# Last stage: the adapters' A arrives in squares of 32 and VectorE turns it, in place of TensorE and ScalarE

**Profile.** The page is one execution under the profiler, slowest core; times in us unless marked ns, Lnnn a source line. Parts: engine busy times, 40 slices in busy tenths (PEclk is TensorE's granted clock), DMA queues, the critical chain, the costliest instruction groups (busy, mean ns, idle before and its releaser), DMA issues.

```text
span 1698.3 us, 35146 instructions
## 1 busy us (share of the span) xinstructions
PE 1667.2 (98%) x12506; PEld 1485.5 (87%) x12506; DVE 844.9 (50%) x1650; ACT 669.3 (39%) x1277; POOL 382.3 (23%) x266
## 2 busy tenths in 40 slices
PE   7999999999999999999999999999999999999999
PEld 6999999988888888887888777788889999999998
DVE  6878788863333333345777767611112332333342
ACT  5676767662433334334554555312122121111110
POOL 0020303032121411233333433311212221111110
PEclk9999999999999999999999999999999999999999
DMA  8896867642232232334443333333436536333241
GB/s 277 268 286 214 244 213 241 224 160 101 99 123 99 102 109 99 111 99 139 126 148 119 111 112 137 111 139 140 156 131 140 143 103 125 97 108 116 89 123 51
DMA packets 176067, 243.46 MB, mean 143 GB/s; under 512 B 86492, under 2 KB 102876, under 8 KB 175460
## 3 DMA queue, kind: packets, MB, share of 16 engines
q1 hardware_dynamic: 175972, 242.15, 45.4%
HBM read 178.90 MB, written 63.20 MB: 143 GB/s over the span
## 4 chain that ended last, share of the span: by engine, by line
PE 94%; DMA 2%; ACT 1%; issue 1%; DVE 1%; SPq 0%; ACTq 0%; DVEq 0%
PE acc L810 56%; PE acc L668 14%; PE wps L810 7%; PE xps L926 2%; PE xps L647 2%; PE xps L795 2%; PE xps L909 2%; PE xps L784 2%; PE xps L740 2%; PE wps L715 2%; PE wps L647 1%; PE wps L657 1%; DMA cT_d<-cT_sb 1%; DMA x_in<-in_x 1%; PE xps L638 1%
## 5 line engine op out<-in xcount | busy, mean ns | idle before, releaser
L810 PE MATMUL acc<-w_hi,act_hi 128*128 128x512 f32 (+1 forms) x1280 | 499.4, 390 | 3.5 <-DVE c_sum L1191 1.4
L810 PE MATMUL acc<-w_lo,act_hi 128*128 128x512 f32 (+1 forms) x1280 | 488.8, 382 | 0.0
L810 PE MATMUL acc<-w_hi,act_lo 128*128 128x512 f32 (+1 forms) x1280 | 488.6, 382 | 0.0
L1445 POOL TENSOR_TENSOR act_lo<-act_raw,act_hi 128x1024 fp32r<-128x1024 f32 x91 | 229.7, 2524 | 775.7 <-ACT act_hi L1011 775.7
L668 PE MATMUL acc<-wc,x_st 128*128 x2048 | 306.6, 296 | 1.7 <-DVE wc L1162 1.1
L810 PEld LDWEIGHTS acc<-w_hi,act_hi 128*128 128x128 f32 x1280 | 241.2, 188 | 51.0 <-issue 6.2
L810 PEld LDWEIGHTS acc<-w_hi,act_lo 128*128 128x128 f32 x1280 | 241.0, 188 | 45.7
L810 PEld LDWEIGHTS acc<-w_lo,act_hi 128*128 128x128 f32 x1280 | 241.6, 189 | 42.1
L668 PEld LDWEIGHTS acc<-wc,x_st 128*128 128x128 f32 x2048 | 267.1, 188 | 7.8 <-issue 3.9
L1279 DVE TENSOR_SCALAR nat<-acc 128x512 f32<-128x512 f32 x64 | 44.3, 692 | 246.5 <-PE acc L810 246.5
L1439 POOL TENSOR_TENSOR c_sum<-c_sum,c_part 128x256 f32<-128x256 f32 x64 | 66.1, 1033 | 305.8 <-DVE c_sum L1191 305.8
(11 more groups left out here) (153 smaller groups left out, 2425.5 us busy)
## 6 DMA issues: line engine op xcount, KB each, us to landing
wc_raw<-in_L_cond_weight SPq DMA_DIRECT2D x128, 256.0 KB, 4.2
x_tr<-xT_d SPq DMA_DIRECT2D x96, 256.0 KB, 3.7
act_raw<-cT_d SPq DMA_DIRECT2D x48, 512.0 KB, 3.9
gl_st<-g_d SPq DMA_DIRECT2D x64, 136.5 KB, 2.7
x_in<-in_x SPq DMA_DIRECT2D x32, 256.0 KB, 4.4
xT_d<-x_tr SPq DMA_DIRECT2D x32, 256.0 KB, 3.7
cT_d<-cT_sb SPq DMA_DIRECT2D x64, 128.0 KB, 3.7
w_raw<-in_L_attn_w_qkv SPq DMA_DIRECT2D x16, 512.0 KB
```

The source lines that it names most:

```text
L810: last = nc.tensor.matmul(dst, a[:, u, k, :], w[:, k, cols], start=(k == 0 and n == 0), stop=(close and k == KC - 1 and n == 2))
L1445: nc.gpsimd.tensor_tensor(act_lo[:, u, :, :], act_raw[:, u, :, :], act_hi[:, u, :, :].bitcast(F32), ALU.subtract).then_inc(act_lo_ready[u], 1)
```

**Old kernel.**

- median of 3 runs: 1699.8 us (1699.34 to 1700.87)
- the profiled execution: 1700.1 us, of which the profile's span is 1698.3 us
- granted TensorE clock, mean: 0.998 of full speed
- TensorE busy: 1667.2 us, 98% of the span
- VectorE, ScalarE, GpSimd busy: 50%, 39%, 23%
- last stage, from about 1433 us to the end: 16 tiles

**Computes.**

```
cond = x @ base_weight.T + base_bias + (x @ A[ids].T) @ B[ids].T
out  = cond @ W.T + b + (mask(gate(cond)) * (cond @ A_ffn.T)) @ B_ffn.T
x    = x + ...
```

**Patch.** A is loaded as four groups of squares: each DMA takes the 16 rows of one sequence and, of every block of 128 columns, the 32 columns of one square, so that the square lies on 32 partitions. Eight DMAs a tile take the place of two, of the same bytes, in runs of 32 numbers (128 bytes). One VectorE instruction turns all 32 squares into `la_T` at once; it stands behind `gates(t)`, and for tile 0 behind the two subtractions of `before_last`. TensorE's transposes, ScalarE's copy and the semaphore `la_turned` go; SyncE waits for `la_ready` in its place. TensorE's wait for `tr_ready[0]` moves to `before_last`.

```diff
-        la_raw = sb("la_raw", [R2, D])
+        la_sq = sb("la_sq", [P, KC, SQ])
...
                 if not (isinstance(t, int) and t == 0):
-                    sp.wait_ge(la_turned, t)
+                    sp.wait_ge(la_ready, t)
                 for s, n in enumerate(adapters):
-                    sp.dma_start(la_raw[s * RANK:(s + 1) * RANK, :],
-                                 lora_a[bass.ds(n, 1), :, :].rearrange("a r i -> (a r) i")).then_inc(la_loaded[s], 16)
+                    squares = lora_a[bass.ds(n, 1), :, :].rearrange("a r (k b j) -> b (a r) k j", b=NB, j=SQ)
+                    for b in range(NB):
+                        sp.dma_start(la_sq[b * SQ + s * RANK:b * SQ + (s + 1) * RANK, :, :], squares[b, :, :, :]).then_inc(la_loaded[s], 16)
...
-            def lora_a_in(t):
-
-                for s in range(2):
-                    pe.wait_ge(la_loaded[s], 16 * t + 16)
...
-            def turn_a(t):
-
-                for k in range(KC):
-                    last = nc.tensor.transpose(xps[0][:, k * R2:(k + 1) * R2], la_raw[:, k * P:(k + 1) * P], ident[0:R2, 0:R2])
-                last.then_inc(la_turned, 1)
...
                 pe.wait_ge(act_loaded[0], acts_in(F, 0, 0))
+                pe.wait_ge(tr_ready[0], uses(O, PAIRS) + 1)
                 lora_u(0, 0)
...
-                    if t == GT - 1 and c == 0:
-                        lora_a_in(0)
-                        turn_a(0)
...
-                        if not (isinstance(t, int) and t == NT - 1):
-                            lora_a_in(t + 1)
...
-                        if not (isinstance(t, int) and t == NT - 1):
-                            turn_a(t + 1)
...
-            def copy_a(t):
-
-                act.wait_ge(la_turned, t + 1)
-                if not (isinstance(t, int) and t == 0):
-                    act.wait_ge(u_done, t)
-                nc.scalar.activation(la_T[:, :, :].rearrange("p k r -> p (k r)"), xps[0][:, 0:KC * R2], ACT.Copy).then_inc(la_ready, 1)
...
+                turn_a(0)
                 dve.wait_ge(bias_row_in, 16)
                 split_u(0, 0, 0)
+
+            def turn_a(t):
+
+                for w in range(2):
+                    dve.wait_ge(la_loaded[w], 16 * NB * (t + 1))
+                if not (isinstance(t, int) and t == 0):
+                    dve.wait_ge(u_done, t)
+                nc.vector.transpose(la_T[:, :, :].rearrange("p k r -> p (k r)"), la_sq[:, :, :].rearrange("p k j -> p (k j)")).then_inc(la_ready, 1)
...
             def main_last(t, i, u):
                 gates(t)
+                if not (isinstance(t, int) and t == NT - 1):
+                    turn_a(t + 1)
                 dve.wait_ge(out_stored[u], 16 * i + 1)
```

More of the change, by code:

```diff
@@ L45, in adaln_attention_ffn @@
     HC = KC // 2
+    SQ = 32
+    NB = P // SQ
     PASSES = 2 * QUARTERS
@@ L224, in adaln_attention_ffn @@
         ident_r_ready, comb_hi, g_stored = (sem(n) for n in ("ident_r_ready", "comb_hi", "g_stored"))
-        la_turned, la_ready = (sem(n) for n in ("la_turned", "la_ready"))
+        la_ready = sem("la_ready")
         u_done, u_masked, u_step, u_ready = (sem(n) for n in ("u_done", "u_masked", "u_step", "u_ready"))
@@ L717, in turn_w @@
                     last.then_inc(w_turned[h], 1)
-            def lora_a_in(t):
-                for s in range(2):
-                    pe.wait_ge(la_loaded[s], 16 * t + 16)
-                if not (isinstance(t, int) and t == 0):
-                    pe.wait_ge(la_ready, t)
-                else:
-                    pe.wait_ge(tr_ready[0], uses(O, PAIRS) + 1)
-            def turn_a(t):
-                for k in range(KC):
-                    last = nc.tensor.transpose(xps[0][:, k * R2:(k + 1) * R2], la_raw[:, k * P:(k + 1) * P], ident[0:R2, 0:R2])
-                last.then_inc(la_turned, 1)
             def lora_u(t, u):
@@ L1073, in main_combine @@
                     nc.scalar.activation(dst, acc3[c][:, 0:FCH], ACT.Copy).then_inc(comb_hi, 1)
-                    if t == GT - 1 and c == 0:
-                        copy_a(0)
             def before_last():
@@ L1084, in main_last @@
                     split_act(F, t + 1, i + u, 1 - u)
-                    copy_a(t + 1)
                 act.wait_ge(gate_step, 6 * t + 2)
```

**Effect.** The kernel needs nearly the same time, 0.33% less.

| | before, on the same chip | after |
|---|---|---|
| median of the runs | 1700.69 us (9 runs, 1697.8 to 1705.94) | 1695.81 us (9 runs, 1692.78 to 1697.84) |
| ratio | | 0.9967 (95%: 0.9954 to 0.998) |
| profiled execution | | 1694.84 us, span 1693.1 us, mean clock 0.996 |

The kernel became faster. By the ratio the gain is 5.6 us (3.4 to 7.8), by the medians 4.9; the sum said 7.8. The ratio turns the 1699.8 of before into 1694.2, which is 2.2 us above the forecast of 1692.0. The median itself, 1695.81, is 0.2 above the top of the range; the kernel before also took 0.9 us longer over its nine runs than in the three that the forecast started from.

The account below looks back on a forecast made before the run. PE (TensorE) was taken to bound the kernel, 94% of the span. Transposes -12.6, stall +3.25, `split_u` wait -0.2, clock +1.7: say -7.8 us, 1700.1 to 1692.3, median 1692.0 us; range 1689.0 to 1695.6.

Parts of the forecast that it names:

- the sum: Whole kernel: -12.6 + 3.25 - 0.2 + 1.7, say -7.8 us, giving a median of 1692.0 us; chance 0.43.
- The transposes: PE's path, 15 tiles of the last stage and one combine tile: 0.79 us less each, 12.6 us in all.
- The stall: Before tile 0's `lora_u`: PE waits once for VectorE's turn, queued behind two subtractions; 3.25 us.
- rival 2: Tile 0: GpSimd's subtraction holds VectorE's first turn 1.84 us longer; gain only 6.0 us, 1693.8 us; chance 0.12.
- The clock: Behind PE's idle time at tile 0: the clock falls to 1.2 GHz, costing 1.7 us; a little likelier than not.
- rival 1: Behind PE's idle time at tile 0: the clock holds; gain 9.5 us, 1690.3 us; chance 0.34.
- The wait of `split_u`: Tile 0, line 868: PE's 0.2 us wait goes, since PE comes later and GpSimd is done.
- The covers: Steady tiles: slack of VectorE, gates, SyncE's loads and A's arrival hides the added work; costed at nothing.
- the loop of the loads: Each tile: turn, eight DMA issues and landing of A take 10.3 us, fitting into a 15.60 us tile.
- the worst case of 15.4: Turn, issues and landing of A with all upper ends, 0.42 + 9.25 + 5.7 us; fits the tile by 0.2.

Follow-up runs that it names:

- early turn: Changed kernel with tile 0's turn behind the subtraction of the last combine tile's first chunk: 1690.8 us against 1702.7, again 1689.74 against 1702.04 (kernel before).
- stall filled: Changed kernel plus 18 matmuls, results unread, in PE's wait ahead of the first `lora_u`: 1693.43 us against 1702.7 for the kernel before.
- no later loads: Changed kernel without the loads of A behind tile 0, whose A serves tiles 1 to 15: 1695.12 us against 1702.99 for the kernel before.
- 16 loads: Changed kernel with each DMA of A split in two, same bytes, 16 a tile: 1695.3 us, ratio 0.9955 to the kernel before.

**Why the prediction was right in its mechanism, and where its size was off.**

- **The transposes, 0.79 us each on PE's path: right.** 9.42 us became 8.63, the tile 15.60, and the kernel with the early turn shows 11.9 us for fifteen. The sixteenth, in the last combine tile, lies ahead of the mark; the chains show it: from first chunk to third 9.69 us before (1419.12 to 1428.81) and 8.88 after (1421.76 to 1430.64), 0.81 less.
- **The stall, 3.25 us once: right.** 3.38 us later start, 3.31 idle; the turn took 0.43 to 0.45, forecast 0.42. That price was borrowed from a subtraction of the same width, so its closeness is partly luck; the release took 0.15 us (1437.85 to 1438.00) and not 0.03.
- **GpSimd holding the first turn (rival 2): it did not.** 0.43 us wholly beside GpSimd's subtraction, as in the other tiles without it (435 to 446 ns over all sixteen). The rule that the prediction cited from the Trainium skill's page "SBUF — State Buffer" (section "Who interferes with whom"), that an instruction with at most one SBUF input outside the two-port modes is free, agrees with this row.
- **The clock: the likelier of two answers came, and rival 1 fell.** A fall came in each of the seven profiles with the stall and at this place in none of the five without it. The 1.7 us is confirmed by 1.58 and 1.6, but only for the short fall; the long one costs 1.2 us more. With three of seven long, the mean is about 1.6 + 0.5 = 2.1 (estimate). The times speak for more: on one chip the kernel with the stall filled has a median 3.5 us below the changed kernel's (1693.43 against 1696.94). So does the clock that is on record for every execution: in the mean 0.9952 over 21 of the changed kernel, 0.9972 over 68 of the kernel before, 0.9969 over the ten with the stall filled. The 0.002 between the first two are 2 x 0.002 x 1695 = 6.8 us at the lower level, as much as one long fall, which cost 8.73 - 5.95 = 2.8 us in its profile. So a fall costs 2 to 3 us in the mean (estimate), where the sum had 1.7. This is the mis-sized term of the sum. The estimate is rough: the early turn has 0.9964 over twelve executions, so falls elsewhere differ too.
- **The wait of `split_u`: gone,** as said.
- **The covers: all held;** those of the gates and of the loop of the loads were also tried to their end. Gates: 1.34 us, forecast 1.18. VectorE behind the turn: 5.65, forecast 5.9. Issues: 5.83 to 6.42 us, forecast 7.8. The loop of the loads was drawn too short, since additions, store and readings stand in it: about 12.6 us where the prediction had 10.3. It fits into the tile all the same, with more room than the worst case of 15.4.
- **The sum: too large a gain.** The last stage shows 7.0 and 5.9 us in the two profiles of the changed kernel, the times 5.6 (3.4 to 7.8) and 5.1 (3.1 to 7.0). Of the missing 2.4 us the long fall explains 0.5 by the count of profiles and 1.1 by the clocks of all executions. The rest is not assigned to a cause: the kernels with no later loads and with 16 loads, whose last stage has the same parts, measured 7.3 and 7.7, and the mean of all four is 6.4. Marks that scatter by 4 to 6 us between two profiles of the kernel before, and times of one kernel that spread over 9 us (1697.22 to 1706.79 in one series), hide a difference of 1 us; whether one remains stays open.

**What to carry to other kernels.**

When work moves from the engine that bounds the kernel to one with idle time, look at the first instance by itself: here fifteen of sixteen turns were free, and the first one, behind work that ends only when TensorE has run dry, gave back 4.8 of 11.9 us until it was put some 10 us earlier (7.7 us ahead of the last combine matmul in place of 2.95 behind it). Read the price of a wait from start to start, not from the list of waits. And where a single profile serves as the base, compare stretches inside it: its marks can stand 4 us off before the changed code begins.

**What the hardware showed that was not expected.**

- VectorE's turn of 128 x 256 float32 numbers takes 0.43 to 0.45 us beside GpSimd as without it, while the cast of line 1343 took 1.47 us for tile 2 (1473.04 to 1474.51, beside GpSimd's subtraction from 1472.05 to 1474.42), against 0.21 for tile 0 (1441.58), where GpSimd had ended.
- SyncE's issue of a DMA took 564 ns (median) for 16 rows of 8 runs, 317 ns for 16 rows of 4 or of 2. Halving the runs saved 247 ns, halving them again nothing.
- After the same idle time of 3.3 us the clock's fall lasted either about 3.4 or 6.8 us, in the same kernel.
